# Decoder on eight cores: attention orders of two cross-attentions and the last outputs of the second MoE

## The edit

Three parts. In f, TensorE's order of the last units is hidden(6), output(4), output(5), hidden(7), output(6), hidden(8), output(7), output(8), where it was hidden(6), output(4), hidden(7), output(5), hidden(8), output(6), output(7), output(8). In e, `e_scores(14)` and `e_scores(15)` are called earlier, `e_turned(2, 3)` ahead of `e_maxima(4)`, and VectorE transposes the output of group 1 (`e_blocks(1)`) after maximum 15 instead of 14. In b, unit 1's turned latents go into the free half of bank 7, so that their transposes no longer wait for a copy; ScalarE takes all exponentials ahead of all copies, and the weighing is split after four blocks instead of three and comes after the last turning.

```diff
--- before.py
+++ after.py
@@ -366,6 +366,7 @@
             return slice(c0, c0 + 512)
 
         TURNED_BANKS = ((6, 7), (0, 7), (3, 1), (2, 4))
+        LATENTS_AT = (0, N, 0, 0)
         OUT_BANKS = (6, 0)
         SUM_BANKS = (7, 6, 3, 2)
         KEY_BANKS = (5, 4, 6, 6)
@@ -766,9 +767,7 @@
                 for mt in range(6):
                     if u == 0 and mt == MT:
                         pe.wait_ge(S["b_exp"], 2)
-                    if u == 1 and mt == MT:
-                        pe.wait_ge(S["b_ptc_act"], 1)
-                    bank, c0 = (context, mt * P) if mt < MT else (latents, (mt - MT) * P)
+                    bank, c0 = (context, mt * P) if mt < MT else (latents, LATENTS_AT[u] + (mt - MT) * P)
                     last = turn(pb(bank, c0, c0 + P), probs_block(u, mt), ident)
                 last.then_inc(S["b_pt"], 1)
 
@@ -776,6 +775,7 @@
 
                 if a == 0:
                     pe.wait_ge(S["b_ptc_dve"], HX * (i + 1))
+                if b == 6:
                     pe.wait_ge(S["b_ptc_act"], HX * (i + 1))
                 for mt in range(a, b):
                     for hd in range(HX):
@@ -814,12 +814,12 @@
             b_turn(1)
             keep_clock(3, 1)
             b_turn(2)
-            b_weigh(0, 0, 3)
             b_turn(3)
-            b_weigh(0, 3, 6)
-            b_weigh(1, 0, 3)
+            b_weigh(0, 0, 4)
+            b_weigh(0, 4, 6)
+            b_weigh(1, 0, 4)
             b_project(0)
-            b_weigh(1, 3, 6)
+            b_weigh(1, 4, 6)
             b_project(1)
             pe.wait_ge(loaded["ew"], 16 * (2 + JY))
 
@@ -889,9 +889,14 @@
                 ahead = len(banks) - 1
                 for q in range(ahead):
                     hidden(q)
-                for q in range(pairs):
-                    if q + ahead < pairs:
+                early = pairs - 4 if L == "f" else pairs
+                for q in range(min(pairs, early + 1)):
+                    if q + ahead < pairs and q < early:
                         hidden(q + ahead)
+                    output(q)
+                for q in range(early + 1, pairs):
+                    if q + 1 < pairs:
+                        hidden(q + 1)
                     output(q)
 
 
@@ -1063,18 +1068,18 @@
             e_scores(13)
             e_maxima(3)
             e_turned(1, 3)
+            e_scores(14)
             e_weigh(1, 1)
             e_turned(2, 0)
-            e_scores(14)
+            e_scores(15)
             e_weigh(1, 2)
             e_turned(2, 1)
             e_weigh(1, 3)
-            e_scores(15)
             e_turned(2, 2)
             e_weigh(2, 0)
+            e_turned(2, 3)
             e_maxima(4)
             e_weigh(2, 1)
-            e_turned(2, 3)
             e_turned(3, 0)
             e_turned(3, 1)
             e_weigh(2, 2)
@@ -1225,7 +1230,8 @@
 
             def b_copy(u):
                 act.wait_ge(S["b_pt"], u + 1)
-                A(PTX[u][:, M:TK], pb(TURNED_BANKS[u][1], 0, N), ACT.Copy).then_inc(S["b_ptc_act"], 1)
+                latents = pb(TURNED_BANKS[u][1], LATENTS_AT[u], LATENTS_AT[u] + N)
+                A(PTX[u][:, M:TK], latents, ACT.Copy).then_inc(S["b_ptc_act"], 1)
 
             def b_copy_out(i):
                 act.wait_ge(S["b_u"], i + 1)
@@ -1233,10 +1239,10 @@
 
             b_exps(0)
             b_exps(1)
+            b_exps(2)
+            b_exps(3)
             b_copy(0)
-            b_exps(2)
             b_copy(1)
-            b_exps(3)
             b_copy(2)
             b_copy(3)
             b_copy_out(0)
@@ -1849,7 +1855,7 @@
             dve.wait_ge(S["e_constants"], 2)
             for w in range(NT * HY // 2):
                 e_maximum(w)
-                if w in (10, 14):
+                if w in (10, 15):
                     e_blocks((w - 10) // 4)
 
             dve.wait_ge(S["e_t"], copied(GY - 1))
```

## What the kernel has to compute

```python
# b: x -> perceiver cross-attention, 2 heads of 64, keys = 512 context rows + 256 latents
attn = softmax(where(mask, qn @ kn.T, -max))            # (2 heads, 256, 768)
out = (attn @ v) @ Wo.T + bo
# e: 16 heads of width 8, 256 queries, 512 keys
scores = einsum('bnhd,bmhd->bhnm', q, k) * scale
attn = softmax(scores, axis=-1)
out = einsum('bhnm,bmhd->bnhd', attn, v).reshape(B, N, 128)
x = x + relu(out @ W1 + b1) @ W2 + b2
# f: 16 routed experts and a shared one, inner width 128
h = silu(x @ w_gate.T) * (x @ w_up.T)                   # per expert
y = sum over experts of combine * (h @ w_down.T)
x = x + y + shared(x)
```

## Baseline

| | |
|---|---|
| time, median of 3 runs | 172.09 us (171.74 to 172.29) |
| the profiled execution's own time | 172.19 us |
| its span on the slowest core (core 3) | 170.4 us |
| spans of the eight cores | 168.7, 170.2, 168.5, 170.4, 170.1, 169.2, 168.7, 169.3 us |
| their mean granted TensorE clock | 1.0, 0.99, 1.0, 0.99, 0.99, 0.997, 0.999, 1.0 |
| busy on core 3: TensorE | 157.6 us (92%) |
| VectorE | 108.2 us (63%) |
| ScalarE | 100.0 us (59%) |
| GpSimd | 80.6 us (47%) |
| granted clock, slice 32 of 40 (132.1 to 136.3 us) | 0.6, all others 0.9 or more |

### Its profile

How to read it: one execution, slowest core, us unless ns; L and a number is a source line. 1 busy time by engine, 2 the same in 40 slices (tenths; PEclk the granted TensorE clock), 3 DMA queues, 4 the chain that set the end, 5 groups by cost and what they waited for, 6 DMA issues and landing times.

```text
span 170.4 us, 3339 instructions; the slowest of 8 cores (168.5 to 170.4 us)
## 1 busy us (share of the span) xinstructions
PE 157.6 (92%) x1179; PEld 111.2 (65%) x1179; DVE 108.2 (63%) x297; ACT 100.0 (59%) x244; POOL 80.6 (47%) x158
## 2 busy tenths in 40 slices
PE   6999999998998999999999989999987899999991
PEld 2485676876764646669999456454443455799991
DVE  1656677767415687669857644799876323676674
ACT  3367787666732457478975453977765743554430
POOL 2406648896995539519800303378673401053240
PEclk9999999999999999999999999999999699999999
DMA  5478999559100000000000340000000000000001
GB/s 114 102 176 260 337 327 263 203 177 336 64 4 0 0 0 0 4 0 0 0 6 2 92 170 0 0 4 0 0 4 0 0 4 0 0 0 6 0 0 31
DMA packets 3427, 11.44 MB, mean 67 GB/s; under 512 B 370, under 2 KB 1651, under 8 KB 2644
## 3 DMA queue, kind: packets, MB, share of 16 engines
q1 hardware_dynamic: 3412, 11.24, 21.6%
HBM read 11.11 MB, written 0.13 MB: 66 GB/s over the span
## 4 chain that ended last, share of the span: by engine, by line
PE 64%; ACT 14%; DVE 12%; issue 4%; DMA 3%; POOL 1%; SPq 0%; DVEq 0%; ACTq 0%
PE PS L250 60%; ACT a_probs L1139 6%; DMA a_wqk<-in_wqk 3%; DVE a_negmax L1464 3%; DVE a_qk_low L1432 2%; ACT b_probs L1223 2%; ACT a_qk_high L1132 1%; DVE e_max L1828 1%; ACT a_probsT L1147 1%; DVE pack_start L1647 1%; PE PS L564 1%; PE PS L624 1%; ACT e_probsT L1360 1%; PE PS L772 1%; POOL b_inv_norms L423 1%
## 5 line engine op out<-in xcount | busy, mean ns | idle before, releaser
L250 PE MATMUL PS<-ones_for_clock 128*128 128x512 bf16 x76 | 22.0, 420 | 1.3 <-POOL ones_for_clock L446 1.3
L423 POOL TENSOR_TENSOR rstd<-bn_mean_var,minus_half 128x1 f32<-128x1 f32 (+2 forms) x8 | 5.3, 672 | 33.2 <-DVE bn_mean_var L1395 19.9
L1828 DVE TENSOR_REDUCE e_max<-PS 128x2 f32<-128x1024 f32 x16 | 18.8, 1220 | 1.8 <-PE PS L250 1.8
L1139 ACT ACTIVATE a_probs<-PS,a_negmax 128x256 f32<-128x256 f32 x32 | 14.8, 472 | 8.2 <-DVE a_negmax L1464 8.2
L1360 ACT ACTIVATE e_probsT<-PS 128x512 f32<-128x512 f32 x28 | 15.0, 599 | 5.2 <-PE PS L250 5.2
L1647 DVE SCALAR_TENSOR_TENSOR pack_start<-PS,router,pack_start 128x128 f32<-128x128 f32 x50 | 14.3, 344 | 4.9 <-PE PS L250 4.7
L462 POOL TENSOR_SCALAR a_probs<-a_probs,a_recip 128x256 f32<-128x256 f32 x32 | 14.9, 480 | 4.6 <-DVE a_recip L1476 4.6
L250 PEld LDWEIGHTS PS<-ones_for_clock 128*128 128x128 bf16 x76 | 7.5, 105 | 10.9 <-issue 4.5
L548 POOL TENSOR_TENSOR hidden<-silu,up 128x256 f32<-128x256 f32 x9 | 6.6, 735 | 14.2 <-ACT silu L1277 14.2
L441 POOL TENSOR_TENSOR c_w_low<-c_w,c_w_high 128x256 fp32r<-128x256 f32 x16 | 11.6, 727 | 1.3
L1277 ACT ACTIVATE silu<-PS 128x512 f32<-128x512 f32 (+1 forms) x17 | 9.9, 581 | 3.9 <-PE PS L250 3.9
(11 more groups left out here) (258 smaller groups left out, 422.6 us busy)
## 6 DMA issues: line engine op xcount, KB each, us to landing
c_w<-in_w SPq DMA_DIRECT2D x2, 1024.0 KB, 12.5
pack_fw<-in_fw SPq DMA_DIRECT2D x1, 1104.0 KB, 12.0
f_gate<-in_fg SPq DMA_DIRECT2D x1, 1088.0 KB, 13.4
f_up<-in_fu SPq DMA_DIRECT2D x1, 1088.0 KB, 6.2
pack_cw<-in_cw SPq DMA_DIRECT2D x1, 1028.0 KB, 17.2
pack_ew<-in_ew SPq DMA_DIRECT2D x1, 838.0 KB
pack_aw<-in_aw SPq DMA_DIRECT2D x1, 768.0 KB, 9.2
a_wv<-in_wv SPq DMA_DIRECT2D x2, 256.0 KB, 3.7
```

The source lines that it names most:

```text
L250: return mm_(o, l, r, start=first, stop=last)
L1139: last = A(PA[h % 4][:, i * N:(i + 1) * N], pb(h % 3, i * N, (i + 1) * N), ACT.Exp, bias=NMXA[:, 2 * h + i:2 * h + i + 1], accum_out=SUMA[ ...
L1828: V.tensor_reduce(ME[g % 2][:, i * JY:(i + 1) * JY].rearrange("p (h a) -> p h a", a=2)[:, :, a:a + 1], PS[:, w % 2 * 1024:(w % 2 + 1) * 10 ...
```

## Forecast, written ahead of the run

The prediction took ScalarE's exponentials to pace block e and TensorE to bound block b once turning starts. It summed 172.09 - 2.7 - 0.1 to 169.3 us, took 169.5 us as likeliest, range 168.6 to 170.9 us.

## On the chip

Run time went down by 1.0%.

The changed kernel takes 170.65 us (median of 11 runs, 169.76 to 171.76) where the kernel before, run beside it, took 172.29 us (11 runs, 171.74 to 173.63). The ratio is 0.9897 with a 95% interval of 0.9859 to 0.9935: faster by 1.0%, 1.8 us. The medians alone give 1.64 us; ratios here are those of the record and need not be the quotient of the two medians. The profiled execution took 171.74 us, its span 169.9 us. One of the eight runs of the kernel before that stand beside experiments 5 and 6 took 189.46 us, with the four cores of one die at clocks of 0.82 to 0.87, and is left out of their ratios.

A forecast was written before the change was run, and what follows sets the result against it.

The forecast's parts named there:

- Step 1: Block e, near the end: the new order removes most of ScalarE's 2.13 us idle time, counted as 1.8 us.
- Step 2: Block e: last maxima late through VectorE's 0.90 us wait for e_scores(14) and group 1's transpose between maxima 14 and 15.
- Step 3: Block e, slow cores: without the idle stretches the clock holds and 0.9 us more comes back.
- Step 4: Slowest core: the slow cores' 0.9 us counted in full, setting the slowest at minus 2.7 us.
- Step 5: Block f's tail: about neutral, unit 8 later by about 0.9 us, 0 give or take 0.2 us.
- Step 6: Block b: bound by TensorE once turning starts, perhaps minus 0.1 us.
- The way to a slower kernel: Blocks b or f: an opened wait drops the clock for about 3 us, giving 172.9 us; chance of slower 0.06.

The follow-up runs named there:

- experiments 5 and 6: The first: kernel before, only block e's score calls and transpose moved, 170.06 us; the second: changed kernel, but only output 5 given out sooner in block f, 169.57 us.

## Review

### Why the prediction was right in its direction and too large in its size

**The main cause of the 1.8 us.** In the second cross-attention (block e) ScalarE's exponentials set the pace, and near the end ScalarE stood idle for 2.13 us: the third head group's last turned scores, `e_turned(2, 3)`, could have run, but stood in TensorE's order behind a call that waited for the last row maxima, and those maxima were late because their scores had been given out late. The change moves both. ScalarE's idle time falls to 0.45 us, and the stage from the first maximum to the transposed output falls from 31.1 to 29.6 us on cores at full clock. With this part of the change alone the kernel took 169.69 us against 172.04 us, ratio 0.9861 (0.9841 to 0.9880).

**Step 1, the order's worth in that stage: forecast 1.8 us, measured 1.5 us.** Right in direction, a little too large: 0.45 us of ScalarE's idle time stay.

**Step 2, its cause.** The forecast named the late score calls and VectorE's transpose between the last two maxima as what made the wait, and took the turned scores' move as a companion. That was half of it. With only the turned scores moved and the maxima as late as before, the stage fell by 1.0 us; with only the score calls and the transpose moved, by 1.1 us; with both, by 1.5 us. Each fills much of the same hole, so they don't add up. Of the two things that the forecast named the transpose hardly counts: the scores for the last maximum were complete at 129.23 us, and the maximum started at 129.31 us, with the transpose just over.

**Step 3, the clock on the slow cores: forecast 0.9 us, measured 1.1 us.** On core 3 TensorE was busy 2.01 us of the 3.5 us from 130.0 us on, and then ran 3.5 us at a granted clock of 0.51, the lower of its two levels (1.2 of 2.4 GHz); three cores of eight did so and took 32.2 to 32.3 us for the stage instead of 31.1 us. With four idle products put into the wait and every order as before, the clock stayed at 1.00 on all eight cores and the stage took 31.1 us; over all runs a mean clock of 0.99 was seen in 13 of 104 executions of a core before, and in none of 48 with the wait filled. So the fall hung on the idle time in that wait, and the order's 1.5 us are not the clock's. The Trainium skill, "TensorE: Matmul & The Clock Gate", section "What's actually happening", says that the throttled clock is the default and that activity releases it; the traces agree, with 0.51 after the stretch that was busy 2.01 of 3.5 us and 1.00 once the wait was filled. The fall is no sure thing, though: core 5 had the same waits (TensorE busy 6.32 us of the 8 us from 126 to 134 us, core 3 6.30 us) and stayed at 1.00.

**Step 4, the slow cores' 0.9 us taken in full as the kernel's: probably too much, and not settled.** The time is that of the slowest of eight cores in each run. Of 13 runs of the kernel before, 9 had a core with a mean clock of 0.99, and their median is 172.16 us; the 4 without one took 171.53 to 171.96 us, since another core then came last at a span of 169.7 us or more. So a fall that costs its core 1.1 to 1.3 us need not cost the kernel as much: the difference of these medians is 172.16 - 171.69 = 0.47 us. The filled wait alone brought the kernel from 172.04 to 171.40 us, which is of that size, though its interval (0.9943 to 1.0005) reaches 1. An estimate from both is 0.5 us in place of the 0.9 us. It rests on few runs: seven more of the kernel before show no difference (171.95 us for the five with such a core, 171.96 us for the two without), and with block e's new order alone the kernel gained 2.35 us, 0.85 us beyond the 1.5 us of the stage.

**Step 5, block f (the second mixture of experts): forecast 0 give or take 0.2 us, measured 0.3 us lost.** The forecast saw that the GpSimd product of the last unit would have little to hide behind, and looked at the wrong unit. Output 5, given out first, delays hidden 7 by its own length (some 0.9 us), and behind hidden 7 stands a chain that nothing else fills: ScalarE's copy and silu, GpSimd's product of 0.73 us, output 7, and six additions of VectorE (1.64 us). Before, the end was ten additions in a row that began at the end of output 6; now VectorE idles 0.63 us and then does the last six. With f's old order put back the block took 21.8 us again; with only output 5 sooner, and output 6 where it had been, it still took 22.0 to 22.1 us. The times of the slowest core don't show this loss (169.78 us without it, 169.57 us with it), but the median span of a core does: 167.0 us with f's old order, 167.3 us with only output 5 sooner. So the change in f's order is a loss that the gain in e covers.

**Step 6, block b (the first cross-attention): forecast 0.1 us gained, measured 0.3 us.** Two kernels that differ in block b's order alone took 20.2 to 20.3 us and 19.9 to 20.0 us there, and a core's median span was 167.3 and 167.0 us. It doesn't show in the time of the slowest core (169.69 and 169.78 us). Which of the moves in b gives it was not tried.

**The way to a slower kernel.** The forecast feared a fall of the clock opened by the new waits in b or f, at 172.9 us. In the trace after the change the clock stayed at 1.00 through both blocks on all eight cores. The figure was also too high in its own terms: its 3 us at half clock lose at most 1.5 us (the measured fall of 3.5 us in block e cost its core 1.1 to 1.3 us), and with the 0.9 us of f's tail that makes 171.9 us from 169.5 us.

**The sum, as measured.** The stage's 1.5 us, the estimated 0.5 us of the clock and block b's 0.3 us, less block f's 0.3 us, make 2.0 us. The medians give 172.29 - 170.65 = 1.64 us, the ratio 1.8 us. Part of what is missing may lie in 3 of the 11 runs (171.71 to 171.76 us), in which some core had a mean clock of 0.99: the other 8 have a median of 170.25 us, 2.0 us below. In the profiled one of these three the fall was in block a (the first self-attention), which the change doesn't touch. TensorE of core 1 there, by stretches (us, busy, granted clock, DMA share, GB/s):

```profile
24.00:28.00 4.00, 1.92 (x20) 1.00 1.01 313
28.00:32.00 4.00, 3.75 (x20) 0.61 0.76 261
```

and the instruction that ended its wait, behind GpSimd's split of a weight that waited for its DMA:

```profile
25.34 0.40 POOL L440 CAST c_w_high<-c_w 128x256 fp32r<-128x256 f32 x1 [4.53 <-DMA c_w<-in_w]
...
27.51 0.66 PE L625 MATMUL PS<-pack_start,a_probs 128*128 128x128 f32 x4 [2.08 <-POOL a_probs L463]
```

By the chain of waits GpSimd came to these probabilities late because its split of the weights of block c (the first mixture), which stands ahead of them in its order, waited until 25.3 us for their DMA. The wait and the low clock behind it together put core 1 some 2 us behind the other seven at the start of block b (56.4 us against 53.3 to 54.7 us). Whether the changed kernel is more prone to this than the one before was not tried. A mean clock of 0.99 was found in 3 of 88 executions of a core after the change and in 13 of 104 before; where the clock fell in the runs without a trace isn't on record.

### What to carry to other kernels

Where an engine sets the pace and stands idle, look for calls that are ready but stand in the feeding engine's order behind one that waits: moving one such call gave 1.0 of 1.5 us here, about as much as making the awaited data come sooner, and the two didn't add up. At the end of a pipeline look at the longest chain behind a product, and not at the engine that is busiest there: here one output put ahead of the last full unit's first step cost 0.3 us. When the time is the slowest of several cores, a loss that strikes one core at random can be worth less than its own length, as another core comes last without it. And an effect of 0.3 us that the slowest core's time hides can show in the median span of all cores.

### What the runs showed of the hardware

The same program with the same waits lost the clock on three cores and kept it on five, in one and the same execution: with TensorE busy 6.30 us (core 3) and 6.32 us (core 5) of the same 8 us, core 3 ran at 0.82 over the following 8 us and core 5 at 1.00. Four idle products, 1.04 us in all, put into the wait left no fall in 48 executions of a core, where 13 of 104, and 7 of 56 in a second series, had one. They cost nothing that could be seen: the stage took 31.1 us with them and, on cores at full clock, without, and the median span of a core was 168.85 us with them and 168.8 us without.

The kernel before, two stretches of core 3 and then of core 5 (us, TensorE busy, granted clock, DMA share, GB/s):

```profile
126.00:134.00 8.00, 6.30 (x72) 0.97 0.00 0
134.00:142.00 8.00, 7.86 (x71) 0.82 0.01 2
```

```profile
126.00:134.00 8.00, 6.32 (x73) 1.00 0.01 2
134.00:142.00 8.00, 7.66 (x75) 1.00 0.01 2
```
